# Attention units of one token block interleaved with the expert layers of the next

## The edit

The block becomes 512 tokens. The attention of a block is cut into 10 units (query projection, 8 pairs, output projection), which are emitted one after each half expert of the next block; those of the last block of a batch entry come behind it in one run. `W1H` and `W2H` now serve one chunk per load. The query and output weights are loaded in their units, for every 512 tokens. A pair computes the scores of one block of 128 keys for both heads, one exponential of 1024 columns, and the two value matmuls. The PSUM tiles change roles: the first expert matmuls write `pE`/`pF`, the second `pSC0`, scores go to `pSC1` alone.

```diff
-    HALF = min(1024, seq)
+    HALF = min(512, seq)
-        yb = sb("yb", [128, NTG, D], F32)
+        yb2 = [sb(f"yb{i}", [128, 4, D], F32) for i in range(2)]
...
+            def att_units(Hh):
...
+                def u_qproj():
+                    emit('sync', lambda e: e.dma_start(
+                            out=W1H[:, :, :],
+                            in_=d_awb[0].rearrange("(c p) o -> p c o", p=128)),
+                         writes=[bW1], extra=ev_aw[0])
...
+                def mk_pair(pr2):
+                    def u_pair():
+                        h0, h1 = 2 * pr2, 2 * pr2 + 1
+                        for kc in range(NKB):
+                            def scm(e, pr2=pr2, kc=kc):
+                                e.matmul(pSC1[:, 0:512],
+                                         kf[0:64, pr2, kc * 128:(kc + 1) * 128],
+                                         qt_sb[0:64, pr2, :],
+                                         start=True, stop=True)
+                                return e.matmul(
+                                    pSC1[:, 512:1024],
+                                    kf[64:128, pr2, kc * 128:(kc + 1) * 128],
+                                    qt_sb[64:128, pr2, :],
+                                    start=True, stop=True)
                             emit('tensor', scm, reads=[bKF, bQT[pr2]],
-                                 writes=[bS0a, bS0b, bS1a, bS1b])
...
+                                 writes=[bS1a, bS1b])
+                            emit('scalar', (lambda kc: lambda e: e.activation(
+                                    out=Xt[kc % 2][:, :], in_=pSC1[:, :],
+                                    func=AF.Exp, scale=SCALE_ATT))(kc),
...
+                            emit('tensor', avm, reads=[bVPX, bXt[kc % 2]],
+                                 writes=[bpC, bpD])
...
+                def u_outproj():
+                    emit('sync', lambda e: e.dma_start(
+                            out=W2H[:, :, :],
+                            in_=d_awb[3].rearrange("(c p) o -> p c o", p=128)),
+                         writes=[bW2], extra=ev_aw[3])
...
+            pending = []
+
+            def drip(k):
+                for _ in range(k):
+                    if pending:
+                        pending.pop(0)()
+
+            for Hh in range(NHALF):
...
+                for e_i in range(NE):
+                    for uh in range(2):
...
+                        drip(1)
...
+                pending = att_units(Hh)
+
+            drip(len(pending))
```

More of the change, by code:

```diff
@@ L36, in build_program @@
     NKB = NK // 128
-    HALF = min(1024, seq)
+    HALF = min(512, seq)
     NHALF = seq // HALF
-    NCH = HALF // 512
     NTG = HALF // 128
@@ L73, in build_program @@
         dbg["vpx"] = nc.dram_tensor("dbg_vpx", [128, NKB * 1040], F32, kind="ExternalOutput").ap()
-        dbg["y"] = nc.dram_tensor("dbg_y", [128, NTG * D], F32, kind="ExternalOutput").ap()
+        dbg["y"] = nc.dram_tensor("dbg_y", [128, (seq // 128) * D], F32, kind="ExternalOutput").ap()
     with ExitStack() as es:
@@ L174, in emit @@
             return ev
-        bXN = Buf("xn"); bY = Buf("y"); bKF = Buf("kf"); bVPX = Buf("vpx")
+        bXN = Buf("xn"); bY2 = [Buf("y0"), Buf("y1")]
+        bKF = Buf("kf"); bVPX = Buf("vpx")
         bW1 = Buf("W1H"); bW2 = Buf("W2H"); bA = Buf("regA")
@@ L452, in build_program @@
                          reads=[pbuf], writes=[bVPX])
-            for Hh in range(NHALF):
+            def att_units(Hh):
                 ht0 = Hh * HALF
[L457 to L546, removed]
-                emit('sync', lambda e: e.dma_start(
-                        out=W1H[:, :, :], in_=d_awb[0].rearrange("(c p) o -> p c o", p=128)),
-                     writes=[bW1], extra=ev_aw[0])
-                emit('sync', lambda e: e.dma_start(
-                        out=W2H[:, :, :], in_=d_awb[3].rearrange("(c p) o -> p c o", p=128)),
-                     writes=[bW2], extra=ev_aw[3])
-                for qt in range(NCH):
-                    q0 = ht0 + qt * 512
@@ L557, in build_program @@
+                yb, bY = yb2[Hh % 2], bY2[Hh % 2]
+                units = []
+                def u_qproj():
[3 more added lines that the diff above has]
+                         writes=[bW1], extra=ev_aw[0])
                     for oc in range(8):
                         pb, pbuf = [(pF, bpF), (pE, bpE)][oc % 2]
-                        emit('tensor', (lambda oc, q0, pb: lambda e: [
+                        emit('tensor', (lambda oc, pb: lambda e: [
@@ L560, in build_program @@
                                 e.matmul(pb[:, :],
                                          W1H[:, cc, oc * 128:(oc + 1) * 128],
-                                         xn[:, cc, q0:q0 + 512],
+                                         xn[:, cc, ht0:ht0 + 512],
                                          start=(cc == 0), stop=(cc == 7))
-                                for cc in range(8)][-1])(oc, q0, pb),
+                                for cc in range(8)][-1])(oc, pb),
                              reads=[bW1, bXN], writes=[pbuf])
@@ L569, in build_program @@
                              reads=[pbuf, bQB], writes=[bQT[oc]])
-                    NKP = NKB // 2
-                    for pr2 in range(8):
-                        for kp in range(NKP):
-                            def scm(e, pr2=pr2, kp=kp):
-                                last = None
-                                for half in range(2):
-                                    kcc = 2 * kp + half
-                                    col = slice(half * 512, half * 512 + 512)
-                                    e.matmul(pSC0[:, col],
-                                             kf[0:64, pr2, kcc * 128:(kcc + 1) * 128],
-                                             qt_sb[0:64, pr2, :],
-                                             start=True, stop=True)
-                                    last = e.matmul(
-                                        pSC1[:, col],
-                                        kf[64:128, pr2, kcc * 128:(kcc + 1) * 128],
-                                        qt_sb[64:128, pr2, :],
-                                        start=True, stop=True)
-                                return last
-                            emit('tensor', scm, reads=[bKF, bQT[pr2]],
-                                 writes=[bS0a, bS0b, bS1a, bS1b])
-                            emit('scalar', (lambda kp: lambda e: e.activation(
-                                    out=Xt[0][:, :], in_=pSC0[:, :], func=AF.Exp,
-                                    scale=SCALE_ATT))(kp),
-                                 reads=[bS0a, bS0b], writes=[bXt[0]])
-                            emit('scalar', (lambda kp: lambda e: e.activation(
-                                    out=Xt[1][:, :], in_=pSC1[:, :], func=AF.Exp,
-                                    scale=SCALE_ATT))(kp),
-                                 reads=[bS1a, bS1b], writes=[bXt[1]])
-                            for hp in range(2):
-                                h = 2 * pr2 + hp
-                                pav, pavb = [(pC, bpC), (pD, bpD)][hp]
-                                def avm(e, h=h, kp=kp, pav=pav, hp=hp):
-                                    e.matmul(pav[0:65, :],
-                                             vpx[:, 2 * kp, h * 65:(h + 1) * 65],
-                                             Xt[hp][:, 0:512], start=(kp == 0),
-                                             stop=False)
-                                    return e.matmul(
-                                        pav[0:65, :],
-                                        vpx[:, 2 * kp + 1, h * 65:(h + 1) * 65],
-                                        Xt[hp][:, 512:1024],
-                                        start=False, stop=(kp == NKP - 1))
-                                emit('tensor', avm, reads=[bVPX, bXt[hp]],
-                                     writes=[pavb])
@@ new lines, in att_units, with avm @@
+                units.append(u_qproj)
+                def mk_pair(pr2):
[12 more added lines that the diff above has]
+                                    start=True, stop=True)
+                            emit('tensor', scm, reads=[bKF, bQT[pr2]],
+                                 writes=[bS1a, bS1b])
+                            emit('scalar', (lambda kc: lambda e: e.activation(
+                                    out=Xt[kc % 2][:, :], in_=pSC1[:, :],
+                                    func=AF.Exp, scale=SCALE_ATT))(kc),
+                                 reads=[bS1a, bS1b], writes=[bXt[kc % 2]])
+                            def avm(e, h0=h0, h1=h1, kc=kc):
+                                e.matmul(pC[0:65, :],
+                                         vpx[:, kc, h0 * 65:(h0 + 1) * 65],
+                                         Xt[kc % 2][:, 0:512], start=(kc == 0),
+                                         stop=(kc == NKB - 1))
```

(126 more changed lines are left out.)

## The computation

```python
xn = layernorm(x)                              # x: 16 x 2048 x 1024
q = xn @ q_w.T + q_b                           # 16 heads of 64
xd = depthwise_conv(xn, width 3, stride 2)     # 1024 keys from 2048 tokens
k = xd @ k_w.T + k_b ; v = xd @ v_w.T + v_b
s = softmax(q k^T / 8) v @ out_w.T + out_b
h = gelu(einsum('nd,edh->neh', xn, w1) + b1)   # all 8 experts, hidden 2048
y = einsum('neh,ehd->ned', h, w2) + b2
g = silu((y * norm_g[:, None, None]).sum(axis=1))
out = x + s * g
```

## The kernel as it stood

| what | value |
|---|---|
| median of 3 runs (lowest, highest) | 6455.89 us (6254.5, 7050.9) |
| the profiled execution, its span on the slowest core | 6260.32 us, 6258.7 us |
| PE / ACT / DVE busy | 5051.4 (81%) / 1701.7 (27%) / 1020.1 us (16%) |
| L479, first expert matmuls | 1796.0 us busy, 8192 of them, 375.5 to 5831.1 us |
| L502, second expert matmuls | 978.6 and 972.1 us busy |
| DMA share and rate, 340 to 800 us, 800 to 1260 us | 0.89, 196 GB/s; 0.88, 191 GB/s |
| the same, 1800 to 2100 us | 0.23, 72 GB/s |
| granted clock at 1415 to 1420, 1420 to 1425, 1425 to 1430 us (attention begins at about 1416) | 1.00, 0.61, 0.50 |
| granted clock at 1580 to 1590, 1590 to 1600 us (dense output projection from 1583.0) | 0.58, 1.00 |
| first query projection of attention | 1401.9 us |
| a pair of heads in attention: product at line 635 | at 1437.48, 1457.99, 1478.60 us |
| table load on ACT ahead of the first exponential (L591) | 1.28 us |

### One profiled run, no edit

The page is one execution under the profiler, slowest core; times in us unless marked ns, Lnnn a source line. Parts: engine busy times, 40 slices in busy tenths (PEclk is TensorE's granted clock), DMA queues, the critical chain, the costliest instruction groups (busy, mean ns, idle before and its releaser), DMA issues.

```text
span 6258.7 us, 62572 instructions; the slowest of 8 cores (6209.1 to 6258.7 us)
## 1 busy us (share of the span) xinstructions
PE 5051.4 (81%) x21220; PEld 1928.0 (31%) x21220; DVE 1020.1 (16%) x1618; ACT 1701.7 (27%) x2645; POOL 177.3 (3%) x218
## 2 busy tenths in 40 slices
PE   1099999996689999996632999999866999999766
PEld 0033433341123444431111344444211344444211
DVE  2211111110011111110023111111100111111000
ACT  3111111125431111135433111111445111111444
POOL 1001010000000000000000000000000000000000
PEclk9999999995679999995655999999865999999765
DMA  8988989820121212120111122121110212222111
GB/s 183 179 195 190 209 183 208 187 78 4 27 54 54 81 67 69 68 75 0 14 41 47 68 68 71 64 79 57 54 27 0 81 68 68 68 68 74 35 14 14
DMA packets 240175, 499.19 MB, mean 80 GB/s; under 512 B 8020, under 2 KB 49108, under 8 KB 239620
## 3 DMA queue, kind: packets, MB, share of 16 engines
q1 hardware_dynamic: 151268, 327.32, 16.8%
q0 software_dynamic: 88608, 167.87, 14.5%
HBM read 478.45 MB, written 109.07 MB: 94 GB/s over the span
## 4 chain that ended last, share of the span: by engine, by line
PE 69%; DMA 12%; ACT 9%; issue 4%; DVE 3%; another core or an unknown queue 1%; POOL 1%; ACTq 0%; DVEq 0%; POOLq 0%; SPq 0%
PE pSC L479 25%; PE pC L502 14%; PE pD L502 13%; DMA qt<-w 4%; PE pSC L579 4%; DMA attn_o<-w 3%; ACT Xt L591 3%; PE pC L603 2%; PE pC L607 2%; PE pD L603 2%; DMA out<-sg 1%; DMA W2H<-w2b 1%; ACT regA L486 1%; ACT recips L619 1%
## 5 line engine op out<-in xcount | busy, mean ns | idle before, releaser
L479 PE MATMUL pSC<-xn,W1H 128*128 128x512 bf16 x8192 | 1796.0, 380 | 14.2 <-DMA W1H<-w1b 10.0
L486 ACT ACTIVATE regA<-pSC,b1Ts 128x512 bf16<-128x512 f32 x1024 | 703.8, 687 | 3105.0 <-PE pSC L479 3104.2
L502 PE MATMUL pC<-W2H,regA 128*128 128x512 bf16 x4096 | 978.6, 382 | 169.7 <-ACT regA L486 140.6
L479 PEld LDWEIGHTS pSC<-xn,W1H 128*128 128x128 bf16 x8192 | 796.6, 98 | 986.8 <-issue 41.2
L502 PE MATMUL pD<-W2H,regA 128*128 128x512 bf16 x4096 | 972.1, 380 | 0.0
L523 DVE SCALAR_TENSOR_TENSOR yb<-pC,yb 128x512 f32<-128x512 f32 x480 | 331.9, 692 | 2460.6 <-PE pC L509 1361.3
L502 PEld LDWEIGHTS pC<-W2H,regA 128*128 128x128 bf16 x4096 | 377.4, 98 | 686.5 <-issue 282.1
L502 PEld LDWEIGHTS pD<-W2H,regA 128*128 128x128 bf16 x4096 | 380.3, 98 | 483.6 <-issue 62.5
L603 PE MATMUL pC<-Xt,vpx 128*65 128x512 bf16 x256 | 148.9, 582 | 375.3 <-ACT Xt L591 293.3
L523 DVE SCALAR_TENSOR_TENSOR yb<-pD,yb 128x512 f32<-128x512 f32 x480 | 331.9, 692 | 610.7 <-PE pD L509 360.3
L591 ACT ACTIVATE Xt<-pSC 128x1024 bf16<-128x1024 f32 x256 | 262.1, 1024 | 476.7 <-PE pSC L583 476.7
(11 more groups left out here) (125 smaller groups left out, 2052.7 us busy)
## 6 DMA issues: line engine op xcount, KB each, us to landing
W1H<-w1b SPq DMA_DIRECT2D x64, 2048.0 KB
W2H<-w2b SPq DMA_DIRECT2D x64, 2048.0 KB
attn_o<-w POOLq DMA_DIRECT2D x32, 1024.0 KB, 14.4
qt<-w POOLq DMA_DIRECT2D x32, 1024.0 KB, 13.8
xt<-x SPq DMA_DIRECT2D x32, 512.0 KB
w1b<-attn_o POOLq DMA_DIRECT2D x16, 1024.0 KB, 6.8
w1b<-qt POOLq DMA_DIRECT2D x16, 1024.0 KB, 6.7
w2b<-attn_o POOLq DMA_DIRECT2D x16, 1024.0 KB, 6.9
```

The lines of the kernel that those rows point to most:

```text
L479: e.matmul(ph, W1H[:, cc, uc * 128:(uc + 1) * 128], xn[:, cc, t0:t0 + 512], start=(cc == 0), stop=(cc == 7))
L486: lambda e: e.activation(out=regA[:, uc, tsub * 512:(tsub + 1) * 512], in_=ph, func=AF.Gelu, bias=b1T[:, uh * 8 + uc, e_i:e_i + 1])
L502: last = e.matmul(py[:, :], regA[:, uc, c0:c0 + 128], W2H[:, uc, ocn * 512:(ocn + 1) * 512], start=(uc == 0), stop=(uc == 7 and uh == 0))
```

## On the chip

Run time went up by 19.7%.

The changed kernel is slower: ratio 1.1972 (95% interval 1.1954 to 1.199) over the kernel before, 7,480 us against about 6,255 us, so 1,225 us are lost.

The account below looks back on a forecast made before the run. TensorE was taken as bound by its matmuls in the expert layers and a serial score, exponential and value chain in attention; 6258 + 340 + 335 + 145 + 60 + 95 = 7233 us, taken as 7180 us, range 6880 to 7350 us.

Parts of the forecast that it names:

- starved first pass: First pass, under weight conversion: holds 16 chunks instead of 32, still ends near 1275 us, the rest come later: +340 us.
- second term: Attention pairs: one key block per step makes a pair 27.4 us instead of 20.6 at the low clock: +335 us.
- the 53 us: Whole sum: lowered from 7233 to 7180 us, as not every chunk would pay for the clock in full.
- the saving at the high clock: 48 interleaved pairs: part of each still has the high clock, about 25.3 us instead of 27.4 us.
- 145 us for the clock: Chunks behind 48 interleaved pairs: each pair lowers the clock, each following chunk loses about 3 us: +145 us.
- 60 us for table loads: Ahead of each interleaved pair: a function-table load of 1.28 us: +60 us.
- 95 us for reloads in the open: Behind the query and ahead of the output projection: weights reloaded, 8 us each, twelve times: +95 us.
- The doubled weight traffic: Expert chunks: apart from the reloads counted, the doubled weight traffic hides under 14 us of matmuls, with no term.

Follow-up runs that it names:

- in bulk: The changed kernel with its attention units emitted in one run behind their own block, none between chunks: 7,180.2 and 7,189.9 us.

## Looking back

### Why the prediction was right in direction and too low

The forecast was slower, 7,180 us with a range of 6,880 to 7,350 us; the kernel took 7,480 us. The loss of 1,225 us has three parts. The largest, and the main cause, is the new form of the attention step, one block of keys at a time in place of two: with the old form put back, and the attention of a block behind it in one run, the kernel fell from 7,180 to 6,654 us, 526 us. Second is the starved first pass: with the first two blocks sharing their weights it fell from 7,180 to 6,802 us, 378 us. Third is interleaving itself: with it taken out the changed kernel fell from 7,480 to 7,180 us, 300 us. With the first two parts put back and no interleaving it took 6,294 us, near the kernel before.

The step of the forecast that failed is its second term, the pair of heads: it was put at 335 us and measured 527 us. A smaller one is the 53 us that were taken off the whole sum.

**Starved first pass: right, and nearly right in size.** The forecast was that half the expert work would be done while the weights are converted, that this pass would still end at 1,275 us, and that 340 us would be lost. The pass hangs on the last piece of weights, as forecast. Its end is not that sharp, 1,231 to 1,291 us over the cores of two executions, and the loss was 344 to 378 us. The 16 chunks that come later were priced at 28.9 us each, but every second one also adds a bias and takes 32.3 us; at both prices the same working gives about 364 us.

**The step of a pair: right in mechanism, mis-sized.** The forecast took 6.8 us more per pair, and 4.7 us for the 48 interleaved ones, where part of the pair was to run at the high clock: 335 us in all. Measured in bulk are 28.6 us against 20.4 us, 8.2 us more in each of 64 pairs: 527 us. The step itself was as forecast (3.01 us for one key block, 4.35 us for two). With one block per step, scores, exponential and value product of both heads form one chain, and nothing of the other head covers the exponential; before, one head's value product ran under the other's exponential, and the way through the chain was paid once for two blocks. Two things were left out, 1.4 us per pair or 90 us in all. The heads end together, so the four denominator activations all follow the last matmul (on the mean 3.60 us to the broadcast, before 2.63 us), and the first step of the next pair waits 0.6 us for the PSUM tile to be read.

The other 101 us are the saving at the high clock, 2.1 us in each of 48 pairs, which did not come. The forecast let the clock fall some 10 us into attention, but the rows it went by say half of that: in the kernel before the mean is 1.00 from 1,415 to 1,420 us and 0.61 from 1,420 to 1,425 us, with attention beginning at about 1,416 us, so the clock fell at about 1,421 us. In the changed kernel it fell 2.4 to 4.7 us after the first matmul of a pair. Here is its granted clock (window, length, then PE, PEld, DVE, ACT and POOL busy, then the clock, DMA share and GB/s), for the first pair of a block, the 7 us behind it and the rest of the chunk, and then for the 7 us behind the next pair:

```profile
1363.00:1392.00 29.00, 12.73 (x33) 2.46 (x34) 0.73 (x2) 12.51 (x14) 0.00 (x0) 0.57 0.22 73
1392.00:1399.00 7.00, 7.00 (x21) 2.65 (x20) 1.16 (x2) 2.62 (x3) 0.00 (x0) 0.60 0.00 0
1399.00:1423.00 24.00, 22.80 (x107) 10.21 (x105) 4.84 (x7) 4.16 (x7) 0.00 (x0) 1.00 0.26 88
...
1453.00:1460.00 7.00, 6.52 (x25) 2.53 (x24) 1.09 (x2) 2.66 (x3) 0.00 (x0) 0.81 0.00 0
```

The high clock was gone during the first or second of the eight steps, and the first one waits for the load of ScalarE's function table ahead of its exponential: an interleaved pair took 29.8 us, 1.1 us more than one in bulk.

**Interleaving: right in mechanism, and each place paid in full.** The forecast summed 145 us for the clock, 60 us for table loads and 95 us for reloads in the open, 300 us before the saving at the high clock, and 300 us is what interleaving cost. Then it took off 53 us from the whole sum, since not every chunk would pay; this step was wrong. The chain of the changed kernel behind two pairs (start, length in us) shows the payment:

```profile
1389.08 0.64 ACT recips L517
1391.70 3.57 PE pE L612 x8
1395.27 2.92 PE pF L612 x8
1398.19 1.73 PE pE L612 x8
...
1452.77 3.28 PE pE L612 x8
1456.11 1.28 ACT L619
1457.41 0.70 ACT regA L619
1458.24 1.89 PE pE L612 x8
```

Behind the first pair the first two groups of 8 matmuls take 3.57 and 2.92 us instead of 1.89 and 1.73 us, at a granted clock of 0.50, 1.2 GHz, up to about 1,397.6 us. Over 15 such chunks ahead of 2,650 us the clock came back 2.7 to 5.9 us after the first expert matmul, 3.7 us on the mean, and the first matmuls of the chunk took 17.6 us, against 15.2 us behind another chunk: 2.4 us, 48 times, is 115 us. The low clock explains about 1.8 us of the 2.4 us. About 0.5 us is a wait for the Gelu, ahead of which ScalarE loads its table again, as behind the second pair above. The Trainium skill, "TensorE: Matmul & The Clock Gate", section "HAM oscillation — how this bites in real kernels", describes a kernel whose clock is gated again in every tile, so that the cost of the transition is paid at each instead of once; this trace agrees, with 0.57 in the pair, 0.60 behind it and 1.00 after.

Entry into a pair cost 1.1 us, 48 times, 55 us; the profile shows a table load of 1.28 us there:

```profile
1363.07 1.28 ACT L496 ACT_TABLE_LOAD   x1 [18.12 <-PE pSC L489]
```

ScalarE had been idle for 18.12 us, but the load began only when the scores were done, so the chain paid for it; no run tried to place it earlier. The Trainium skill, "ScalarE: Activation LUTs", section "What ACT_TABLE_LOAD costs", gives about 2.66 us per switch with its drain; an estimate by that figure is 128 us for 48 entries, and the 1.1 us measured here are below it.

The rest is in the two units with reloads. The query projection with its reload takes 22.7 us instead of 13.9 us and finds the clock low behind it (2.5 us more in the next chunk). The output projection starts 9.9 us after the last expert matmul, in bulk 3.2 us after the last pair, 6.7 us more. This makes 18 us per block, 108 us in six. The three sum to 278 us, and that is what the blocks themselves show: 809 to 813 us each against 763 to 767 us in bulk, 46 us in each of six. Some 20 us of the 300 us lie outside these blocks and are not traced to a cause, so the exact match with the forecast's 300 us is in part luck. Taking two units at a time, which halves the places and hides both reloads, gave 7,293.5 us, 187 us less.

**What interleaving could not give.** TensorE runs its instructions in the order in which they were emitted, and a pair stood between two chunks as a whole. So TensorE waited 1.43 us for each exponential with expert matmuls ready behind it; no wait within a pair was filled.

**The doubled weight traffic: right that it hides.** With both parts put back, no interleaving and the blocks still at 512 tokens, the kernel took 6,294 us against about 6,255 us. So 2 MB of weights per 14 us of matmuls, and the attention weights loaded for every 512 tokens, cost some 40 us at most.

### What to carry to other kernels

When an engine runs its instructions in order, work placed between whole units fills none of the waits inside them. To fill those, the other work would have to stand between the score matmuls and the value matmuls of a step; no run here tried it. Count what each change of work costs (here 2.4 us on the way back to the experts, 1.1 us on the way in, and the buffers that must be reloaded). If a smaller block is needed to make interleaving possible, first price what the block size and the buffers carried: how much work hid the weight conversion, and how many key blocks shared one trip through the chain. Price a unit from one end to the other, its last step and the first step of the next included, and not only its repeated step. When terms of a forecast are each read from rows, do not shave their sum.

### What was not expected of the hardware

The forecast took the clock to last some 10 us into attention. In 16 pairs amid dense work (the changed kernel ahead of 2,650 us) it fell to 0.50 between 2.4 and 4.7 us after the pair's first matmul and stayed there to the pair's end; in 15 chunks behind such a pair it came back after 2.7 to 5.9 us of dense matmuls. So a pair of 29 us amid dense work had almost none of the high clock. The kernel before had shown much the same, a fall about 5 us into attention. Beyond that, the chip did what the rows of the kernel before show.
